# Two-layer flamingo block: weight scales made earlier, layer 0 reordered, four weight splits moved to GpSimd

**Profiler page.** One profiled execution on the slowest core, in us unless ns is written; L12 is line 12 of the kernel. 1 busy time (PEld: TensorE's weight loads), 2 busy tenths in 40 slices (PEclk: granted clock), 3 DMA queues, 4 the chain that ended last, 5 costly groups with the idle time before them and its releaser, 6 DMA issues.

```text
span 700.1 us, 18135 instructions
## 1 busy us (share of the span) xinstructions
PE 638.2 (91%) x6335; PEld 496.8 (71%) x6335; DVE 593.4 (85%) x1813; ACT 540.5 (77%) x1914; POOL 185.2 (26%) x214
## 2 busy tenths in 40 slices
PE   1976899987788999999999999999999999999977
PEld 0974788765565777787767777787767777777746
DVE  3895597876589999999999999999999999989683
ACT  4557257464668989898898889898898889898845
POOL 2541008400221413132231413132231413131211
PEclk9999899998889999999999999999999999999999
DMA  6753025000000000000000000000000000000000
GB/s 171 159 118 94 1 66 177 1 2 1 1 1 1 2 6 0 4 0 4 0 4 4 0 4 0 4 0 4 0 4 4 0 4 0 4 0 5 5 1 8
DMA packets 13638, 15.11 MB, mean 22 GB/s; under 512 B 2179, under 2 KB 10780, under 8 KB 13349
## 3 DMA queue, kind: packets, MB, share of 16 engines
q1 hardware_dynamic: 10660, 13.63, 7.5%
q10 hardware_dynamic: 2944, 1.05, 0.6%
HBM read 13.64 MB, written 1.05 MB: 21 GB/s over the span
## 4 chain that ended last, share of the span: by engine, by line
PE 78%; ACT 7%; DVE 6%; issue 5%; DMA 1%; ACTq 1%; POOL 1%; POOLq 0%; DVEq 0%
PE bank L1825 8%; PE bank L1793 7%; PE bank L1782 6%; PE bank L1656 5%; PE bank L1657 5%; PE bank L1658 5%; PE bank L1709 5%; PE bank L1811 5%; PE bank L1723 4%; PE bank L1716 4%; PE bank L1730 4%; PE bank L1692 2%; PE bank L1743 2%; PE bank L1702 2%; PE bank L1573 2%
## 5 line engine op out<-in xcount | busy, mean ns | idle before, releaser
L511 POOL TENSOR_TENSOR merge_region<-merge_region,late_region 128x512 f32<-128x512 f32 x64 | 71.8, 1121 | 106.7 <-DVE late_region L1231 106.7
L711 ACT ACTIVATE merge_region<-bank,late_region 128x128 f32<-128x128 f32 x256 | 90.0, 392 | 0.1
L760 ACT ACTIVATE early_region<-bank,late_region 128x64 f32<-128x64 f32 x256 | 76.6, 336 | 0.1
L526 POOL TENSOR_TENSOR early_region<-early_region,late_region 128x512 f32<-128x512 f32 x32 | 34.4, 1078 | 149.0 <-DVE late_region L1340 149.0
L1825 PEld LDWEIGHTS bank<-expert_region,early_region 128*128 128x128 f32 x512 | 62.9, 192 | 4.7 <-ACT early_region L778 0.9
L1825 PE MATMUL bank<-expert_region,early_region 128*128 128x128 f32 x512 | 64.0, 275 | 0.4 <-ACT early_region L778 0.4
L1793 PE MATMUL bank<-expert_region,w1n 128*128 128x512 f32 x128 | 63.8, 603 | 0.0
L444 POOL TENSOR_TENSOR late_region<-late_region,minus_half 128x1 f32<-128x1 f32 (+1 forms) x40 | 26.3, 657 | 133.8 <-DVE late_region L1164 118.1
L711 ACT ACTIVATION_READ_ACCUMULATOR merge_region<-bank,late_region 128x1 f32 x256 | 59.3, 232 | 0.0
L760 ACT ACTIVATION_READ_ACCUMULATOR early_region<-bank,late_region 128x1 f32 x256 | 58.6, 229 | 0.0
L1716 PEld LDWEIGHTS bank<-ident,merge_region 128*128 128x128 f32 x256 | 33.0, 146 | 30.9 <-issue 24.2
(11 more groups left out here) (326 smaller groups left out, 1898.6 us busy)
## 6 DMA issues: line engine op xcount, KB each, us to landing
expert_region<-in_L_ffn_TW SPq DMA_DIRECT2D x4, 1024.0 KB
x_all<-in_x SPq DMA_DIRECT2D x4, 256.0 KB, 6.1
early_region<-in_ctx ACTq DMA_DIRECT2D x4, 256.0 KB, 9.2
expert_region<-in_L_ffn_w_out SPq DMA_DIRECT2D x1, 1024.0 KB, 15.0
out_x<-w1n SPq DMA_DIRECT2D x16, 64.0 KB, 1.5
wq<-in_L_xattn_Wq SPq DMA_DIRECT2D x1, 512.0 KB
wk<-in_L_xattn_Wk SPq DMA_DIRECT2D x1, 512.0 KB
value_region<-in_L_xattn_Wv SPq DMA_DIRECT2D x1, 512.0 KB
```

What stands on the lines that cost most here:

```text
L511: nc.gpsimd.tensor_tensor(part, part, rinv[:, 4 * j:4 * j + 4].unsqueeze(2).to_broadcast([P, 4, S]), ALU.mult).then_inc(t["x_pn"].sem, 1)
L711: ins = nc.scalar.activation(Pm[:, 4 * j + h, :], bank[S_BANK[j]][:, h * S:(h + 1) * S], ACT.Exp, bias=nmx[:, 4 * j + h:4 * j + h + 1], ac ...
L760: ins = nc.scalar.activation(P2[:, g, at], bank[T_BANK[g]][:, at], ACT.Exp, bias=nm2[:, g, h:h + 1], accum_out=den[:, g, h:h + 1])
```

**Old kernel.**

| | before |
|---|---|
| median of 3 runs | 701.2 us (699.24 to 701.4) |
| profiled execution | 701.82 us, span 700.1 us |
| PE busy | 638.2 us (91%) |
| DVE busy | 593.4 us (85%) |
| ACT busy | 540.5 us (77%) |
| POOL busy | 185.2 us (26%) |

**Reference program.**

```python
x = x + tanh(g_xattn[0]) * L0_xattn(layernorm(x), ctx)    # one bilinear attention, then feats @ W_qv
x = x + tanh(g_ffn[0]) * L0_ffn(layernorm(x))             # FFN with W + sum_e g[b, e] * TW[e] per batch
x = x + tanh(g_xattn[1]) * L1_xattn(layernorm(x), ctx)    # 16 heads of 64, q and k RMS-normed
x = x + tanh(g_ffn[1]) * L1_ffn(layernorm(x))             # routed attention, below

# L1_ffn, per batch and group g of 4: top 128 tokens are queries, top 64 are keys and values
q, kv = queries @ w_q[g].T, key_values @ w_kv[g].T        # 8 heads of 64
o = softmax(q @ k.T * 64 ** -0.5) @ (v * sigmoid(kv_score))
o = (o @ w_out[g].T) * sigmoid(q_score)                   # then the mean over the groups
```

**Change tried.**

- Four of the sixteen product turns (numbers 2, 6, 13, 16) are scaled by ScalarE into f32 in SBUF; GpSimd makes both f16 parts from there. VectorE makes the low part of the other twelve.
- The spread of the maxima and the scales are made among the last batches of the experts' FFN.
- The small transposes and most of the copies behind them are made at the start of the experts' FFN; the products wqk come first, then W_out's turns, then wvo; the null value parts come ahead of the null key parts.
- Layer 0: the context loads are split over two queues with one semaphore per group, and TensorE, VectorE, ScalarE and GpSimd take the groups' steps in new orders.
- W1's and W2's rows are loaded so that `shared(n)` is read with stride 1 instead of stride 8.

```diff
+POOL_TURNS = (2, 6, 13, 16)
+        scaled_turns = [PT2[:, 4 * i:4 * i + 4, :] for i in range(4)]
@@ shared
-            w = w[:, chunk:chunk + FI * R2].rearrange("p (i r) -> p r i", r=R2)
-            return w[:, 4 * k:4 * k + 4, FI // 2 * (n % 2):FI // 2 * (n % 2 + 1)].unsqueeze(2).to_broadcast([P, 4, B, FI // 2])
+            w = w[:, chunk:chunk + FI * R2].rearrange("p (u r i) -> p u r i", u=2, r=R2)
+            return w[:, n % 2, 4 * k:4 * k + 4, :].unsqueeze(2).to_broadcast([P, 4, B, FI // 2])
+        def lows(n):
+            return 4 + sum(1 for t in range(n + 1) if (t < 2 * G or t >= 3 * G) and t not in POOL_TURNS)
@@ sync
+            c_in = ctx_1024.rearrange("b s d -> s b d")
+            for w in flows[2:4]:
+                load(c_all[:, w.group, :], c_in[:, w.group, :], ld_c[flows.index(w)])
...
             for c in range(FC):
-                load(w1n[:, c, :], W1.rearrange("(v c r) h -> c v r h", c=FC, r=R2)[c], ld_l0)
-            load(w2n[:, :], W2, ld_l0)
+                for u, half in enumerate((TOP, LOW)):
+                    load(w1n[half, c, :], W1.rearrange("(u i c r) h -> u c r i h", u=2, c=FC, r=R2)[u, c], ld_l0)
+            for u, half in enumerate((TOP, LOW)):
+                load(w2n[half, :], W2.rearrange("(u i r) f -> u r i f", u=2, r=R2)[u], ld_l0)
@@ gpsimd, step
+            def turn_parts(i, n):
+                pool.wait_ge(prep_ev_act.sem, n + 1)
+                nc.gpsimd.tensor_copy(prep_to(n, 0), scaled_turns[i]).then_inc(pool_hi.sem, 1)
+                pool.wait_ge(pool_hi.sem, i + 1)
+                nc.gpsimd.tensor_tensor(prep_to(n, 1), scaled_turns[i], prep_to(n, 0), ALU.subtract).then_inc(pool_lo.sem, 1)
...
                 go(x_root, i + 2)
+                if at(i, -2):
+                    for k, n in enumerate(POOL_TURNS):
+                        turn_parts(k, n)
@@ scalar
-            squared_in(0), squared_in(1), squared_in(2), squared_in(3), context_turned(0), turned_in(0)
...
+            squared_in(0), squared_in(1), squared_in(2), context_turned(0), squared_in(3), turned_in(0)
...
+            attended(2), weights_turned(3), exp_batch(3), attended(3), squared_out(0), squared_out(1)
+            squared_out(2), turned_out(0), turned_out(1), gate_weights_turned(), squared_out(3), gate_hidden(0)
...
-                        ins = nc.scalar.activation(prep_to(n, 0), prep_from(n), ACT.Copy, scale=w_scale[:, prep_col(n)])
+                        to = scaled_turns[POOL_TURNS.index(n)] if n in POOL_TURNS else prep_to(n, 0)
+                        ins = nc.scalar.activation(to, prep_from(n), ACT.Copy, scale=w_scale[:, prep_col(n)])
@@ vector, layer 0
-            mean_product(0), batch_max(3), mean_product(1), mean_token(0), mean_weights(0), mean_token(1)
-            mean_weights(1), mean_product(2), mean_token(2), residual(0), mean_out(0), mean_weights(2)
-            mean_product(3), variance_out(0), mean_token(3), mean_weights(3), norm_out(0), residual(1)
-            residual(2), mean_out(1), mean_out(2), residual(3), variance_out(1), mean_out(3), variance_out(2)
-            norm_out(1), norm_out(2), variance_out(3), norm_out(3)
...
+            batch_max(1), spread_max(3), batch_max(2), mean_product(0), batch_max(3), mean_token(0)
+            inverse_sums(3), mean_weights(0), mean_product(1), mean_product(2), mean_token(1), mean_token(2)
+            mean_weights(1), mean_weights(2), residual(0), mean_product(3), mean_out(0), mean_token(3)
+            residual(1), variance_out(0), mean_out(1), mean_weights(3), residual(2), variance_out(1)
+            norm_out(0), mean_out(2), norm_out(1), residual(3), variance_out(2), mean_out(3), norm_out(2)
+            variance_out(3), norm_out(3)
@@ vector, experts' FFN
+            kept_small()
             for b in range(B - NS):
...
+            column(3, wo_nat.rearrange("p g f -> p (g f)"))
             add_ffn(B - NS, 0)
-            column(3, wo_nat.rearrange("p g f -> p (g f)"))
-            for s in range(1, NS):
-                add_ffn(B - NS + s, s)
+            spread_weights()
+            add_ffn(B - NS + 1, 1)
+            add_ffn(B - NS + 2, 2)
+            weight_scales()
+            add_ffn(B - NS + 3, 3)
@@ vector, step(-2), at the same places
-                    weight_scales(), kept(4, 5, 6, 7)
+                    kept(0, 1, 3)
-                    kept(8, 9, 10)
+                    kept(4, 5)
-                    kept(11, 12)
+                    kept(7, 12)
-                    kept(13, 14, 15)
+                    kept(14, 15)
-                    kept(16, 17, 18, 19)
+                    kept(17, 18, 19)
-                    kept_small()
+                    kept_null_blocks()
@@ tensor
-            turn_context(0), turn_context(1), turn_context(2), turn_context(3), turn_in(0), turn_in(1)
...
+            turn_context(0), turn_in(0), turn_context(1), turn_context(2), turn_in(1), similar(0)
...
@@ tensor, step(-2)
-                    turn(0), turn(1), turn(2), turn(3), spread_max_weights(), turn_pair(4), turn_pair(6), pe.wait_ge(scales_up.sem, 2)
+                    pe.wait_ge(scales_up.sem, 2), turn_pair(0), turn_pair(2), turn_pair(4)
-                    turn_pair(8), turn_pair(10)
+                    turn_pair(6), turn(8), turn(9)
-                    turn_pair(12), turn_pair(14), turn_pair(16), turn_pair(18), turn_small(), turn_key_parts(), turn_value_parts()
+                    turn(10), turn(11), turn_pair(12), turn_pair(14), turn_pair(16), turn_pair(18), turn_value_parts()
+                    turn_key_parts()
```

More of the change, by code:

```diff
@@ L231, in flamingo_two_layers @@
         xn2_parts = halves[:, D:2 * D].bitcast(F16).rearrange("p (t d) -> p t d", t=2)
-        w_wide = qn[:, 0:3 * P].rearrange("p (s j) -> p s j", s=3)
+        w_wide = merge_w_region[:, 512:512 + 3 * P].rearrange("p (s j) -> p s j", s=3)
         nkd = halves[:, 512 + GP * D:]
@@ L259, in flamingo_two_layers @@
         ld_x = [signal(f"ld_x{i}") for i in range(B // GB)]
-        ld_c = [signal(f"ld_c{i}") for i in range(2)]
+        ld_c = [signal(f"ld_c{i}") for i in range(B // GB)]
         ld_sim = signal("ld_sim")
@@ L273, in flamingo_two_layers @@
         prep_ev_act = signal("prep_ev_act")
+        small_ps = signal("small_ps")
+        pool_hi = signal("pool_hi")
+        pool_lo = signal("pool_lo")
         spread_ready = signal("spread_ready")
@@ L353, in prep_to @@
         def prep_to(n, part):
-            product, m = (wqk, n - G) if n < 3 * G else (wvo, n - 3 * G)
+            product, m = (wqk, n) if n < 2 * G else (wvo, n - 3 * G)
             return product[:, part, 4 * m:4 * m + 4, :]
+        def lows(n):
+            return 4 + sum(1 for t in range(n + 1) if (t < 2 * G or t >= 3 * G) and t not in POOL_TURNS)
         def prep_col(n):
-            return slice(0, 1) if n < 3 * G else slice(1, 2)
+            return slice(0, 1) if n < 2 * G else slice(1, 2)
+        small_bank = bank[6][:, 0:P]
         x1_out = bank[1][:, 0:S]
@@ L395, in _ @@
             load(tb2[E:E + 1, :], b2.rearrange("(o f) -> o f", o=1), ld_l0)
-            sp.wait_ge(ld_l0.sem, 16 * 13)
+            sp.wait_ge(ld_l0.sem, 16 * 18)
             for u, half in enumerate((TOP, LOW)):
@@ L559, in _ @@
             c_in = ctx_1024.rearrange("b s d -> s b d")
-            for i, w in enumerate(flows):
-                load(c_all[:, w.group, :], c_in[:, w.group, :], ld_c[i // 2])
+            for w in flows[0:2]:
+                load(c_all[:, w.group, :], c_in[:, w.group, :], ld_c[flows.index(w)])
             act.wait_ge(ld_const.sem, 32)
@@ L633, in gate_hidden @@
                                          accum_out=hsum[:, GB * g + q:GB * g + q + 1])
-            squared_in(0), squared_in(1), squared_in(2), squared_in(3), context_turned(0), turned_in(0)
[L636 to L642, removed]
+            squared_in(0), squared_in(1), squared_in(2), context_turned(0), squared_in(3), turned_in(0)
+            context_turned(1), context_turned(2), turned_in(1), context_turned(3), turned_in(2), turned_in(3)
+            exp_rows(0), exp_rows(1), exp_rows(2), exp_rows(3), exp_batch(0), weights_turned(0)
+            weights_turned(1), weights_turned(2), exp_batch(1), exp_batch(2), attended(0), attended(1)
+            attended(2), weights_turned(3), exp_batch(3), attended(3), squared_out(0), squared_out(1)
+            squared_out(2), turned_out(0), turned_out(1), gate_weights_turned(), squared_out(3), gate_hidden(0)
+            up_weights_turned(), turned_out(2), down_weights_turned(), gate_hidden(1), turned_out(3)
+            gate_hidden(2), gate_hidden(3)
             meet(act)
@@ L805, in step @@
                 if at(i, -2):
-                    kept(0, 1, 2, 3, 4, 5, 6, 7)
+                    kept(0, 1, 2, 3, 4, 5)
                 go(squares, i + 2, 1, 0)
@@ L813, in step @@
                 if at(i, -2):
-                    kept(8, 9, 10, 11)
+                    kept(6, 7, 8, 9)
                 go(squares, i + 2, 1, 1)
```

(137 more changed lines are left out.)

28 lines of the change are left out of this document (3 added, 25 removed).

**Effect.** Faster: a run takes 0.51% less time than it did.

| | before | after |
|---|---|---|
| median time | 701.3 us | 696.67 us |
| ratio to before, 95% interval | 1 | 0.9949 [0.993, 0.9968] |
| profiled execution: time, span | 701.82, 700.1 us | 695.25, 693.5 us |
| PE, DVE, ACT, POOL busy | 638.2, 593.4, 540.5, 185.2 us | 631.6, 586.3, 541.0, 193.4 us |

The change makes the kernel 0.5% faster, by 4.6 us in the medians where 9.6 us were forecast. In a later comparison the unedited change had a ratio of 0.9964 [0.9937, 0.9991] to the kernel before.

The account below looks back on a forecast made before the run. TensorE, almost always busy, bounds layer 1's steady loop; other engines set the pace ahead of it, where the change acts. Layer 0's 4.0 plus the preparation's 6.0, less about 0.5, give 9.5 us: 691.7 us, range 686 to 698.

Parts of the forecast that it names:

- The failing step: Preparation: 6.0 us off in all, from early scales 2, null parts 2.5 and splits off VectorE 1.5.
- the 2 us forecast for early scales: Preparation: ScalarE waited 2.20 us for the first scaled turn; scales made inside the experts' stage save about 2 us.
- The term mis-sized: Experts' stage: about 0.5 us of cost for kept_small, subtracted from the gains.
- Splits on GpSimd: Preparation: four splits off VectorE are 2.7 us, about 1.5 of it on the chain; GpSimd has time.
- The threat: Preparation: GpSimd's eight passes stretch VectorE's work, layer 0 meets new waits; about 704 us, chance of slower 0.04.
- The end of the preparation: TensorE's 4.19 us wait before the null parts: small copies moved earlier and value parts first save about 2.5 us.
- Layer 0: right on average: Layer 0, ahead of the steady loop: new orders and split context loads save 4.0 us.
- Both moves that the forecast named: Layer 0: earlier TensorE start by context order and two queues, about 1.5 us; squares into ScalarE's idle stretch, about 2.5 us.
- What was left out: Mixing: the contiguous reads were counted as no gain.

**Why the forecast gain was twice the measured one.**

**What the time came from.** The gain is layer 0's and the mixing's. That half alone took the kernel from 699.59 to 695.1 us (0.9933); the half with the early scales, the new preparation order and GpSimd's splits alone took it from 699.59 to 703.69 us (1.005). The forecast was 9.6 us, of which 5.5 net should have come from the second half and 4.0 from layer 0. The change as a whole gave 4.6 us in one comparison (0.9949) and 2.0 us in another (0.9964).

**The failing step: the preparation.** The prediction counted W_out's four turns as an obstacle ahead of the first scaled product and took 6 us off the preparation in all. It never asked where the turns would go and what they had covered. From its first matmul to the first key product of batch 0 the preparation took 25.76 us before and 25.46 us after. The cause is the order: before, W_out's turns, which only ScalarE has to copy out, ran (142.38 to 144.35 us) while VectorE was normalizing batches 0 and 1 and spreading the maxima, and the first two pairs only needed those copies. In the change the products come first, and they need VectorE's low parts, which are written behind that normalizing: VectorE's first low part starts at 140.04 us, 2.7 us after the first product, and TensorE, with its four banks full, waits 2.10 us for the first two of them. Then W_out's turns, now in the middle, wait 0.97 and 0.82 us for low parts of products. With nothing but the turns put back in front, the stretch of products and turns fell from 19.52 to 15.49 us and the time to 691.31 us (0.9878), and the preparation in all to 21.43 us: 4.3 us below before. So this one order took 4.0 us back. Even without it the stage gained 4.3 and not 6 us. With the turns in front ScalarE's first scaled turn came 3.09 us after TensorE's first matmul of the stage, instead of 4.95 us: the 2 us forecast for early scales came (1.9). But those 2 us and the 1.5 us for the splits on GpSimd did not add up: products and turns together got 1.9 us shorter (17.39 to 15.49 us), not 3.5. TensorE still waits 0.95 and 1.32 us for low parts there; which of the two terms is lost in that is not shown.

**The term mis-sized: the experts' stage.** 0.5 us were allowed for what moved into it; it took 42.23 instead of 39.61 us, 2.6 us more. With VectorE's copies of the small transposes moved to late in the stage it took 41.02 us, so 1.2 us go with those copies, which held back the staging of the next weights (TensorE's wait of 1.11 us). Another 0.52 us are TensorE's wait at the end, until the scales were there at about 137.2 us; with W_out's turns in front that wait is gone and the stage takes 41.65 us. The remaining 0.9 us fit the six matmuls of the spread of the maxima (0.94 us), which only changed places; no run took them out alone.

**Splits on GpSimd: near, and the threat did not come true.** 1.5 of 2.7 us on the chain were forecast. With the splits given back to VectorE the products took 21.10 instead of 19.52 us, 0.67 of it at the lower clock, so 0.9 to 1.6 us. The threat was that GpSimd's passes would stretch VectorE's work. But a low part took 0.69 to 0.75 us beside a GpSimd pass, and 0.68 to 0.75 us in the kernel before, without one. It reads a PSUM bank and one SBUF operand (and a scale), whereas the weightings of layer 0 that took 4.08 instead of 1.14 us read two SBUF operands. Beside the slow ones stood these products of GpSimd, which read SBUF too (timeline of the kernel before):

```profile
39.49 3.81 POOL L478 TENSOR_TENSOR merge_region<-merge_region 128x512 f32<-128x512 f32 x3 [2.75 <-ACT merge_region L609]
```

The Trainium skill, "SBUF — State Buffer", section "SBUF: two separate sides", states that VectorE and GpSimd exclude each other when VectorE's operation has two SBUF inputs and GpSimd's reads SBUF; these rows agree.

**The end of the preparation: right.** 2.5 us were forecast from the copies moved away and the value parts going first. From the last product to the first key product it took 5.94 instead of 8.37 us, 2.4 us less, in every trace with this part of the change.

**Layer 0: right on average, unsteady.** 4.0 us were forecast. Six traces with the new orders reach the mixing at 68.67, 69.45, 69.03, 72.30, 70.72 and 73.08 us, on average 70.5, against 74.31 and 74.15 us without: 3.7 us. Both moves that the forecast named show. TensorE starts at 11.6 to 12.7 instead of 14.35 us. ScalarE's squares of the second group start at 50.17 and 53.26 us in the two traces of the change, where they had started at 57.68 us: they moved into its idle stretch. No run took the two moves apart, so 1.5 and 2.5 us each are not shown. The spread goes with TensorE's clock: in 18 to 34 us the six traces were granted 0.89, 0.79, 0.79, 0.73, 0.73 and 0.72, in the order of their starts of the mixing (68.67, 69.03, 69.45, 70.72, 72.30 and 73.08 us). The forecast had no term for it. Whether the new order, whose TensorE waits 1.59 and 1.35 us for VectorE in that stretch, costs clock against the old one is not shown: there four turns of x took 1.09 us at 23.11 us and 0.60 us at 27.26 us, so the kernel before had a slow stretch too. The Trainium skill, "TensorE: Matmul & The Clock Gate", Part 1, states that the number of matmuls at the lower clock differs between executions of one kernel; the two traces of the unedited change, 0.89 and 0.72, agree.

**What was left out: the mixing.** The stride-1 read was counted as nothing. It shows in the row of VectorE's sixteen evictions, before and after (lines: busy us, mean ns):

```profile
L1018 DVE TENSOR_TENSOR merge_region<-bank,merge_w_region 128x512 f32<-128x512 f32 x16 | 16.7, 1075 | 3.8 <-PE bank L1559 3.8
```

```profile
L1042 DVE TENSOR_TENSOR merge_region<-bank,merge_w_region 128x512 f32<-128x512 f32 x16 | 10.7, 682 | 4.7 <-PE bank L1591 4.7
```

From 1075 to 682 ns each, and the mixing from 24.9 to between 22.8 and 24.2 us, 1.6 us less on average. Before, VectorE fell behind with its evictions and maxima, and TensorE waited for it once (timeline):

```profile
93.71 1.04 PE L1559 MATMUL bank<-attn_region,expert_region 64*128 64x128 f32 x13 [1.14 <-DVE merge_region L1018]
```

This wait stands in both traces with the old read and in none of the six with the new one. The range of 22.8 to 24.2 us goes with the granted clock of the mixing, 0.94 to 0.88 (0.92 before). No run changed the read alone. The Trainium skill, "Vector Engine (DVE) Microarchitecture Reference", section 5.2, states that a stream runs at full rate only in runs of at least two adjacent 4-byte words; a step of eight words against a step of one agrees with it here, at 393 ns more for 512 elements.

Together, up to the first key product: 3.7 + 1.6 - 2.6 + 0.3 = 3.0 us. What follows it was another 1.2 us shorter in the two traces of the change, for which no cause is shown. The sum, 3.0 to 4.2 us, lies between the two measured differences of the medians (4.6 and 2.0 us). The trace of the change that stood beside the result happened to be one with the fast layer 0; its span is 6.6 us shorter, and, taken by itself, it overstates the gain.

**Left open.** What the spread of the maxima costs among the experts, why 1.7 of the 6 us are missing from the preparation even with the turns in front, where the 1.2 us behind it come from, and why layer 0's clock falls lower in some executions than in others.

**What to carry to other kernels.**

Before work is moved from the head of a stage, ask what it covered: here four turns that need one engine hid the time in which another engine was not yet free, and moving them behind cost 4.0 us, more than four splits taken from the "busy" engine gave. When an engine seems to set the pace, look at what it is waiting for in its own written order; work put early into a stage without slack for it comes back as a wait in that stage. And when two traces are compared, compare stages that both runs repeat, since the start of one code differed by 4.4 us between two executions.

**What the runs showed of the hardware.**

- Evictions of 128x512 f32 out of PSUM with an SBUF operand took 1075 ns with that operand read at a step of 32 bytes and 682 ns at a step of 4 bytes.
- The same code reached its mixing stage at 68.67 us in one execution and at 73.08 us in another, with a granted clock of 0.89 and 0.72 in 18 to 34 us.
- Four transposes of 128x128 f32 took 1.09 us where the granted clock was 0.50 and 0.60 us where it was 1.00. In the kernel before they took 1.09 us at 23.11 us too, though the profile's row gives 1.00 for 18 to 34 us.
- GpSimd took 0.61 us to cast 128x512 f32 to f16 and 1.16 us to subtract, without a visible effect on VectorE's low parts, which read PSUM and one SBUF operand (0.69 to 0.75 us beside it, 0.68 to 0.75 us without).
